# Group norm and depthwise convolution on eight cores: the order of the first three channels, the owner of channel 0's addition and the steps of the left-over columns are changed

**Trace summary.** How to read it: one execution, slowest core, us unless ns; L and a number is a source line. 1 busy time by engine, 2 the same in 40 slices (tenths; PEclk the granted TensorE clock), 3 DMA queues, 4 the chain that set the end, 5 groups by cost and what they waited for, 6 DMA issues and landing times.

```text
span 183.7 us, 5082 instructions; the slowest of 8 cores (182.6 to 183.7 us)
## 1 busy us (share of the span) xinstructions
PE 162.5 (88%) x1940; PEld 153.7 (84%) x1940; DVE 150.5 (82%) x263; ACT 146.0 (79%) x188; POOL 151.0 (82%) x208
## 2 busy tenths in 40 slices
PE   0096979989897899999998999999989999999991
PEld 0042769879896899999998999999989999999990
DVE  6788755899799999999899999999994757575752
ACT  6840288999997799799977987999869879999630
POOL 7899938958999899997969899979597999875440
PEclk9999999999999999999999999999999999999999
DMA  5999999999999999988999589999989548080485
GB/s 138 229 294 355 286 204 316 365 280 301 339 311 289 345 325 203 361 189 240 348 234 374 125 241 271 390 346 277 230 334 300 89 150 263 31 330 10 176 321 206
DMA packets 16779, 47.85 MB, mean 260 GB/s; under 512 B 2462, under 2 KB 3915, under 8 KB 16756
## 3 DMA queue, kind: packets, MB, share of 16 engines
q1 hardware_dynamic: 14097, 43.12, 72.0%
q0 software_dynamic: 1152, 2.77, 9.8%
q10 hardware_dynamic: 1507, 1.64, 2.8%
HBM read 28.05 MB, written 19.47 MB: 259 GB/s over the span
## 4 chain that ended last, share of the span: by engine, by line
PE 57%; DMA 18%; DVE 14%; SPq 6%; issue 2%; ACT 1%; ACTq 1%; DVEq 0%
PE cps L1057 25%; PE tps L1024 18%; DMA xin<-in_x_dram 15%; PE cps L1068 12%; DVE xL L904 5%; SPq L412 4%; DMA bias_strip<-bstrip 3%; DVE bns L850 3%; DVE xin L912 2%; PE tps L1021 1%; PE cps L1061 1%; DVE bns L859 1%; ACT rstrip L760 1%; DVE tmp L893 1%; DVE spread L873 1%
## 5 line engine op out<-in xcount | busy, mean ns | idle before, releaser
L1057 PE MATMUL cps<-band,xT 122*128 122x168 f16 (+1 forms) x864 | 76.2, 232 | 0.7 <-ACT y L730 0.5
L708 ACT ACTIVATE xT<-tps 120x1280 f16<-120x1280 f32 x47 | 58.1, 1237 | 11.6 <-PE tps L1021 11.6
L628 POOL TENSOR_TENSOR xin<-xin,y 128x490 f32<-128x490 f32 x47 | 53.4, 1135 | 14.6 <-DVE xin L912 13.4
L904 DVE TENSOR_TENSOR xL<-tps,xT 120x1152 f16<-120x1152 f32 x47 | 63.2, 1345 | 1.8 <-ACT xT L708 1.8
L1057 PEld LDWEIGHTS cps<-band,xT 122*128 122x128 f16 x864 | 62.5, 97 | 2.0 <-issue 1.0
L1024 PE MATMUL tps<-ident,z 128*120 128x128 f32 x432 | 55.1, 273 | 4.6 <-DVE xL L904 3.2
L1024 PEld LDWEIGHTS tps<-ident,z 128*120 128x120 f32 x432 | 46.7, 137 | 5.7 <-issue 4.6
L700 ACT ACTIVATE z<-xin,norm 128x720 f32<-128x720 f32 x48 | 47.8, 997 | 0.1
L1068 PE MATMUL cps<-band,xL 122*128 122x168 f16 (+1 forms) x432 | 45.9, 232 | 0.0
L912 DVE SCALAR_TENSOR_TENSOR xin<-cps,chan,xin 128x378 f32<-128x378 f32 (+1 forms) x44 | 26.7, 608 | 18.1 <-PE cps L1068 17.7
L850 DVE BATCH_NORM_STATS2 bns<-xin 128x6 f32<-128x448 f32 x63 | 36.1, 610 | 1.0 <-DMA xin<-in_x_dram 1.0
(11 more groups left out here) (91 smaller groups left out, 105.3 us busy)
## 6 DMA issues: line engine op xcount, KB each, us to landing
out_dram<-xin SPq DMA_DIRECT2D x47, 392.0 KB, 11.9
xin<-in_x_dram SPq DMA_DIRECT2D x18, 560.0 KB, 14.9
xin<-in_x_dram SPq DMA_DIRECT2D x18, 476.0 KB, 14.8
xin<-in_x_dram SPq DMA_DIRECT2D x12, 392.0 KB, 9.3
band<-taps_strip POOLq DMA_DIRECT2D x24, 112.5 KB, 7.9
rband<-rest_strip ACTq DMA_DIRECT2D x9, 105.0 KB
out_dram<-xin ACTq DMA_DIRECT2D x1, 392.0 KB, 2.8
rband<-rest_strip SPq DMA_DIRECT2D x3, 105.0 KB
```

The costliest lines, as they stand in the source:

```text
L628: nc.gpsimd.tensor_tensor(xs, xs, y[:, i % 2, :].rearrange("p (r w) -> p r w", w=WIDTHS[1]), ALU.add).then_inc(sum_done, 1)
L708: nc.scalar.activation(xT[0:KP, i % 3, :], tps[0:KP, i % 2, 0:(NT + 1) * P], ACT.Copy).then_inc(hi_ready, 1)
L904: nc.vector.tensor_tensor(xL[0:KP, i % 3, :], tps[0:KP, i % 2, 0:NT * P], xT[0:KP, i % 3, 0:NT * P], ALU.subtract).then_inc(lo_ready, 1)
L1057: nc.tensor.matmul(dst[:, :, col:col + cols], xT[0:KB, i % 3, t * P:(t + 1) * P], mats[part][:, :, off:off + cols], start=(t, part) == (sp ...
```

**Starting point.**

| | before |
|---|---|
| three runs, us | 187.69, 187.81, 186.69 (median 187.69) |
| profiled execution: span of the slowest core, us | 183.7 (other cores 182.6 to 183.1) |
| busy share PE / DVE / ACT / POOL | 88% / 82% / 79% / 82% |
| half 0 added by VectorE (L912) | 0.608 us each |
| window 36 to 50 us: busy PE / DVE / ACT / POOL, us of 14.00 | 13.40 / 12.98 / 13.55 / 11.18 |
| window 50 to 62 us: busy, us of 12.00 | 9.43 / 11.82 / 10.19 / 11.70 |
| window 62 to 175 us: busy, us of 113.00 | 111.30 / 96.04 / 99.71 / 95.76 |
| granted TensorE clock of the core | 1.000 |

**Computes.**

```python
# x: (32, 384, 56, 56) float32
n = group_norm(x, 32 groups of 12 channels, eps=1e-5)       # no scale, no bias
out = (dwconv(n, w77, 3, 3) + dwconv(n, w53, 2, 1) + dwconv(n, w35, 1, 2)
       + dwconv(dwconv(n, w7w, 0, 3), w7h, 3, 0)
       + dwconv(dwconv(n, w5w, 0, 2), w5h, 2, 0)
       + (b77 + b53 + b35))                                  # all depthwise, stride 1
return x + out
```

**Patch.** The first three channels (0, 1, 2) are convolved before the transposes of the channel two ahead, where before it was the first two. `take_second_half` for channels 1 and 2 moves to steps 0 and 1 of ScalarE. Channel 0's second half is added by VectorE, straight out of PSUM, ahead of `low(0, 1)`, so that ScalarE and GpSimd have nothing to do with channel 0's sum. Channel 2 is taken out of `TAKEN`, so VectorE adds its half 0. No statistics are taken in step 0; they are spread over steps 1 to 6, some of them ahead of `low`. The left-over columns of a group's chunk 0 stay at step 8 of the group before, those of chunk 1 move from step 0 to step 11 of the group before, those of chunk 2 from step 4 to step 3. The load of the third chunk's band for group 0 moves behind GpSimd's step 1.

```diff
--- before.py
+++ after.py
@@ -85,13 +85,19 @@
 
 
     N_EARLY = [9, 8, 0, 0]
-    STAT_COUNTS = [[3, 3, 3, 3, 3, 4, 2, 1, 2, 2, 2, 2],
+    STAT_COUNTS = [[0, 3, 4, 3, 3, 3, 5, 1, 2, 2, 2, 2],
                    [2, 2, 2, 2, 2, 1, 1, 1, 2, 2, 2, 1],
                    [2, 2, 2, 2, 2, 2, 1, 0, 0, 0, 0, 0],
                    [0] * CG]
 
 
-    TAKEN = (2, 3, 4, 5, 6)
+    TAKEN = (3, 4, 5, 6)
+
+
+    CONV_FIRST = 3
+    STATS_AHEAD_OF_LOW = {1: 2, 2: 1}
+
+    REST_STEPS = {3: (0, 2), 8: (1, 0), 11: (1, 1)}
 
 
     TRIPLE_AT, SCALE_AT = 6, 7
@@ -263,7 +269,7 @@
 
         def added(n):
 
-            return n - taken(n)
+            return n - taken(n) + (1 if n else 0)
 
         def taken(n):
 
@@ -278,6 +284,13 @@
 
         def last_group(g):
             return g == GROUPS - 1
+
+        def rest_due(g, i):
+
+            if i not in REST_STEPS:
+                return None
+            d, k = REST_STEPS[i]
+            return (g + d, k) if g + d < GROUPS else None
 
         def later(g, i, d):
 
@@ -447,7 +460,7 @@
                 for k in range(NCH):
                     if last_group(g) and k == NCH - 1:
                         for i in range(k * CHUNK, CG - 1):
-                            sp.wait_ge(sum_done, g * CG + i + 1)
+                            sp.wait_ge(sum_done, g * CG + i)
                             store_channel(sp, g, i)
                         continue
                     ahead = k + AHEAD
@@ -455,7 +468,7 @@
                     load_first = (g2, k2) in LOADED_AHEAD_OF_STORE
                     if load_first:
                         load_when_stored(g, k)
-                    wait(sp, sum_done, g * CG + (k + 1) * CHUNK)
+                    wait(sp, sum_done, g * CG + (k + 1) * CHUNK - 1)
                     store(sp, g, k)
                     if g2 < GROUPS and not load_first:
                         load_when_stored(g, k)
@@ -599,7 +612,7 @@
                     pad_rows(0, j * TRIO, (j + 1) * TRIO, side).then_inc(pad_ready, 1)
                 if j == 2:
                     normalise_last(0, 3)
-            load_band(pool, 0, 2)
+                    rest_high(0, 1)
 
             def steps(g):
                 for i in range(CG):
@@ -607,14 +620,15 @@
                     g2, i2, there = later(g, i, 4)
                     if there:
                         normalise_last(g2, i2)
-                        if i2 % CHUNK == 0:
-                            rest_high(g2, i2 // CHUNK)
+                    due = rest_due(g, i)
+                    if due:
+                        rest_high(*due)
                     if i == SCALE_AT and not last_group(g):
                         pad_values(g + 1)
                         pool.wait_ge(values_ready, g + 2)
                         for side in range(2):
                             pads(g + 1, 0, side)
-                    if n < LAST:
+                    if 0 < n < LAST:
                         if n in TAKEN:
                             pool.wait_ge(first_taken, taken(n + 1))
                             xs = x_half(g % XRING, i, 0)
@@ -623,12 +637,16 @@
                             pool.wait_ge(first_added, taken(n + 1))
                         else:
                             pool.wait_ge(half_added, added(n + 1))
-                        pool.wait_ge(y_ready, n + 1)
+                        pool.wait_ge(y_ready, n)
                         xs = x_half(g % XRING, i, 1)
                         nc.gpsimd.tensor_tensor(xs, xs, y[:, i % 2, :].rearrange("p (r w) -> p r w", w=WIDTHS[1]),
                                                 ALU.add).then_inc(sum_done, 1)
-                    if there and i2 % CHUNK == 0:
-                        rest_low(g2, i2 // CHUNK)
+                    if n == 0:
+                        rest_low(0, 1)
+                    if due:
+                        rest_low(*due)
+                    if n == 1:
+                        load_band(pool, 0, 2)
                     if i % CHUNK == 0 and i and not last_group(g):
                         pool.wait_ge(half_done[0], g * CG + i)
                         load_band(pool, g + 1, i // CHUNK - 1)
@@ -726,7 +744,7 @@
 
                 n = g * CG + i
                 act.wait_ge(half_done[1], n + 1)
-                wait(act, sum_done, n - 1)
+                wait(act, sum_done, n - 2)
                 nc.scalar.activation(y[:, i % 2, :].rearrange("p (r w) -> p r w", w=WIDTHS[1]), c_half(1), ACT.Identity,
                                      scale=chan[:, n:n + 1]).then_inc(y_ready, 1)
 
@@ -785,14 +803,15 @@
             nc.scalar.activation(xT[0:KP, 0, 2 * BANK:(NT + 1) * P], tps[0:KP, 0, 2 * BANK:(NT + 1) * P], ACT.Copy).then_inc(rest_hi_ready, 1)
             normalise(0, 2)
             high(0, 1)
-            act.wait_ge(chan_ready, 1)
-            take_second_half(0, 0)
             normalise(0, 3)
             high(0, 2)
 
             def steps(g):
                 for i in range(CG):
-                    if 0 < g * CG + i < LAST:
+                    if g * CG + i < CONV_FIRST - 1:
+                        act.wait_ge(chan_ready, 1)
+                        take_second_half(g, i + 1)
+                    elif CONV_FIRST <= g * CG + i < LAST:
                         take_second_half(g, i)
                     g2, i2, there = later(g, i, 4)
                     if there:
@@ -801,15 +820,14 @@
                         take_first_half(i)
                     if i == SCALE_AT and not last_group(g):
                         standard_deviation(g + 1)
-                    g2, i2, there = later(g, i, 4)
-                    if there and i2 % CHUNK == 0 and i2:
-                        rest_copy(g2, i2 // CHUNK)
+                    due = (0, 1) if g * CG + i == 0 else rest_due(g, i)
+                    if due and due[1]:
+                        rest_copy(*due)
                     g2, i2, there = later(g, i, 3)
                     if there:
                         high(g2, i2)
-                    g2, i2, there = later(g, i, 4)
-                    if there and i2 == 0:
-                        rest_copy(g2, 0)
+                    if due and not due[1]:
+                        rest_copy(*due)
                     if i % CHUNK == 1 and i > CHUNK and not last_group(g):
                         load_rest_and_bias(g + 1, i // CHUNK - 1)
                     if i == 1 and g > 0:
@@ -917,6 +935,8 @@
                 if g * CG + i == LAST:
                     add_half(g, i, 1)
                     dve.wait_ge(half_added, added(LAST) + 1)
+                if g * CG + i == 0:
+                    dve.wait_ge(half_added, 1)
                 add_half(g, i, 0)
 
             dve.wait_ge(weights_loaded, 16)
@@ -974,8 +994,9 @@
                                     ALU.subtract).then_inc(lo_first_ready, 1)
             dve.wait_ge(hi_first_ready, 1)
             nc.vector.tensor_tensor(xL[0:KP, 0, 0:BANK], tps[0:KP, 0, 0:BANK], xT[0:KP, 0, 0:BANK], ALU.subtract).then_inc(lo_ready, 1)
+            dve.wait_ge(chan_ready, 1)
+            add_half(0, 0, 1)
             low(0, 1)
-            dve.wait_ge(chan_ready, 1)
 
             def steps(g):
 
@@ -990,10 +1011,13 @@
                         reciprocal(g + 1)
                         scale_and_shift(g + 1)
                     g2, i2, there = later(g, i, 2)
+                    at = sum(STAT_COUNTS[g][:i])
+                    sooner = STATS_AHEAD_OF_LOW.get(g * CG + i, 0)
+                    for of, p in pieces[at:at + sooner]:
+                        statistics(of, p)
                     if there and (i != TRIPLE_AT or last_group(g)):
                         low(g2, i2)
-                    at = sum(STAT_COUNTS[g][:i])
-                    for of, p in pieces[at:at + STAT_COUNTS[g][i]]:
+                    for of, p in pieces[at + sooner:at + STAT_COUNTS[g][i]]:
                         statistics(of, p)
                         if p >= PER and p % PER == 0:
                             aggregate(of, p // PER - 1)
@@ -1045,8 +1069,10 @@
                 for h in (1, 0):
                     if h == 0:
                         wait_first_half_free(pe, n)
+                    elif n == 1:
+                        pe.wait_ge(half_added, 1)
                     else:
-                        wait(pe, y_ready, n)
+                        wait(pe, y_ready, n - 1)
                     dst = c_rows(h)
                     for t, col, cols, off in spans[h]:
                         if n == 0 and t == T_BANKS:
@@ -1125,7 +1151,7 @@
             def steps(g):
                 for i in range(CG):
                     g2, i2, there = later(g, i, 2)
-                    ahead = there and g * CG + i > 1
+                    ahead = there and g * CG + i >= CONV_FIRST
                     if ahead:
                         transpose(g2, i2)
                     if i % CHUNK == 0:
```

**Effect.** Slower: a run takes 0.57% more time than it did.

The kernel with the change took 187.55 us (median of 20 runs) and the kernel before, timed beside it, 186.69 us (20 runs): ratio 1.0057, 95% interval 1.0034 to 1.0080. It is 0.6% slower, about 1.1 us. Against the 187.69 us from which the forecast counted, that is 188.8 us. Some executions of any kernel take far longer than its others, and the ratios here leave them out, so they are not the quotients of the medians.

The account below looks back on a forecast made before the run. The chain of waits was taken to run through the load of the next group's last chunk, then VectorE's statistics and `low`, not TensorE. Sum: 187.69 - 0.3 (closing) + 0 (left-over steps) = 187.4 us, range 186.3 to 188.6.

Parts of the forecast that it names:

- TensorE's gain would turn into a longer wait: First twelve channels: most of the two microseconds freed on TensorE turns into a longer wait for `low`.
- 2 us were foreseen: TensorE: about 1.4 us of wait gone between conv 1 and conv 2, another 0.72 us before the chunk 2 transpose.
- VectorE would close the statistics 0.3 us sooner: VectorE, some 19.5 us left to do from about 35.3, closes the statistics at about 54.9 instead of 55.2 us.
- everything behind would only be shifted: Behind the statistics' closing, spread, norm and the transposes at 61 us shift by those 0.3 us only.
- the left-over steps would cost about nothing net: Moved left-over steps: stalls of 0 to 0.2 us at up to six places, old one gone at three, net about 0.
- The strongest way to slower that the forecast named: Six moved steps each hold ScalarE until `y` is 0.4 us late: 2.4 us lost, 189.8 us; slower by over 1%: 0.07.

**Why the forecast was wrong.**

**It forecast 0.3 us faster, and the kernel is 1.1 us slower (ratio 1.0057).** The main cause: the change frees 1.4 us on TensorE in the first eight channels, but VectorE's closing of the next group's statistics sets the date of convolution 9, and the change brings that closing no sooner. TensorE's gain turns into a longer wait, and what followed this wait, half clock on four cores and a held `spread` on three, cost more than the shift of the closing itself.

In the traces, counted from the first convolution and as the median of the cores, convolution 9 comes 1.57 us later (31.48 before, 33.05 with the change). Of this 0.68 us are the chain behind the closing: `spread` goes from 24.76 to 25.08 us (0.32 later), the `low` behind `norm` from 28.22 to 28.90 us (0.68 later). The other 0.9 us are the cores on which the clock of TensorE had fallen to 0.50 or VectorE's `spread` was held, six of the eight; on the two cores that escaped both, convolution 9 stands at 32.16 and 32.00 us. At the last convolution 1.37 us are left on the median core and 0.46 on those two. In 15 of the 18 timed executions of the kernel with the change from which the ratio is taken, the slowest core is one with a granted clock as low as on those that fell (0.991 or less), and such cores take 0.9 us longer than the others.

That the closing is the limit is shown by leaving out three statistics pieces of VectorE's list, 1.6 us: convolution 9 came 2.5 us sooner in the kernel with the change and not at all in the kernel before, and the change, 1.13 us behind at convolution 14 with the full list, was 0.87 us ahead. The timed ratio did not follow (1.0033): in the profiled execution three cores, the slowest among them, then lost 1.7 to 2.8 us at the next load. That a later closing without the long wait costs little is shown by putting the left-over steps back: the closing was 0.56 us later than before, TensorE waited 0.39 us for it and not 0.8, no core fell and no `spread` was held, and the time was that of the kernel before (ratio 1.0005, 0.9975 to 1.0036).

**That TensorE's gain would turn into a longer wait: right.** TensorE was 1.39 us early at convolution 7 (2 us were foreseen; convolutions 4 and 5 gave about 0.5 back, waiting for ScalarE).

**That VectorE would close the statistics 0.3 us sooner, at 54.9 instead of 55.2 us: this step failed.** The sum of the list came out right: the cores end the last statistics piece between 54.3 and 55.1 us. The date that it was set against was not typical. The 55.2 us of before came from the slowest core, core 0, where the load for the last chunk landed late; it starts its spread 25.64 us behind its first convolution, the other seven cores 24.25 to 24.85, and they end the last piece between 54.1 and 54.7 us. Six of those seven never waited for a load in these statistics, the other one 0.2 us. Against them the change closes 0.3 us later.

**That everything behind would only be shifted: this failed too, for three reasons.**
- TensorE's wait of 0.8 us for the spread and 0.95 us for `low`, where it was 0.5 us in all, is followed on three cores by half clock, and so it is on a fourth that waited 1.78 and 0.95 us; at half clock the next ten products took 1.56 instead of 0.87 us. The forecast counted a wait on TensorE as free. The Trainium skill says in "TensorE: Matmul & The Clock Gate", section "What's actually happening", that a hardware monitor sets the clock by how busy TensorE has recently been, at 1.2 or 2.4 GHz. The windows agree: TensorE was busy 0.54 of 2 us, then the granted clock was 0.50.
- GpSimd's additions and pad rows now lie elsewhere against VectorE's short instructions. On three cores `spread` took 1.17 us, against 0.34 to 0.46 before and 0.20 on the other five, and the last instruction of `norm` takes 0.68 us on all eight, where it took 0.23 on seven. The Trainium skill, "SBUF — State Buffer", section "SBUF: two separate sides", says that VectorE and GpSimd have one port pair in common, held for a whole instruction by whoever starts first, which touches VectorE instructions in a two-port mode and, against a GpSimd instruction that reads SBUF, those with two SBUF inputs. The row of `spread`, two SBUF inputs, started 0.02 us behind GpSimd's addition and ended with it, agrees.
- On the slowest core of the profiled execution the next load (issued from 50 us on, landed at 84.2) cost another 1.13 us at convolution 17.

With dummy products that kept TensorE busy, and GpSimd's addition ordered behind the spread, the clock and the spread were clean on all cores and the last convolution came 0.6 us sooner, but the timed ratio was 1.0077, with 0.6 us more between the last convolution and the end. So the removal shows those 0.6 us in the trace only.

**That the left-over steps would cost about nothing net: this missed by 0.4 us.** The steps to convolutions 13, 25 and 37 are now 0.34 us longer than the steady 2.99 us, waiting for `y`; before, those to 14, 26 and 38 were longer, by 0.69, 0.21 and 0.21 us. That the sum is the same (from convolution 12 to the last 106.6 us now, 106.7 before) comes of the kernel being late there: on the one core of before that was 1.5 us late, the first of the old places cost 0.22 us and not 0.69. Kernels that differ in the left-over steps alone show 0.4 us more with the new ones: 106.6 against 106.2 us with the rest of the change, 107.1 against 106.7 without it. In time, the rest of the change with the steps put back measured 1.0005 and the steps alone 1.0022; the two together cost 1.0057, and only together did TensorE wait 0.8 us for the spread with cores falling to half clock behind it. The strongest way to slower that the forecast named, ScalarE holding `y` 0.4 us late at six steps, showed at three, at about 0.1 us each more than in the old places.

**The size of the range.** 188.8 us lies just outside 186.3 to 188.6. It was built from one core's chain and from the spread of three timed runs, and had no term for what a longer wait does to the clock.

What stays open: how the 1.1 us of the timed runs divide among the closing, the half clock, the held instructions, the left-over steps and the late load; the count of slow-clocked cores says only that the half clock is on the path in most executions. And the 0.3 us of the closing are not taken apart: with channel 2's half 0 given back to ScalarE the closing came 0.74 us later, not sooner (ratio 1.0083), since ScalarE was as full; channel 0's second half was not tried by itself.

**What to carry to other kernels.**

Before time is moved off one engine, find the date that the next join waits for, on a typical core and not only on the slowest one: a gain ahead of a join that another engine's full list sets is worth nothing, and it becomes an idle stretch that can cost clock. Where two engines' lists are both full, giving work back from one to the other can make both later, as it did here. And leaving out a little of the suspected work, in both versions, tells at once whether the reordering could pay and what limit stands behind the first. A stall that adds up to the same before and after can be two effects that cancel; versions that differ in that one part show it.

**What the runs showed of the hardware.**

- With the change, three cores fell to half clock (1.2 GHz) behind waits of 0.8 and 0.95 us with two short products between them, and one behind 1.78 and 0.95 us; two cores that also waited 1.79 and 0.95 us did not fall, and neither did two that waited 0.8 and 0.95. With 0.39 and 0.95 us (left-over steps put back) no core fell, with 0.6 and 0.95 us (channel 2's half given back) three did. Which core falls is not read from the length of its wait alone.
- Over 18 timed executions the cores with such a fall, mean granted clock 0.991 or less, took 0.9 us longer than the others.
- A VectorE instruction of 36 elements with two SBUF operands took 1.17 us when GpSimd's addition had started 0.01 to 0.03 us ahead of it, and 0.20 us when the two started together or it was ahead; GpSimd's then took 1.20 instead of 1.14 us.
- 22 more products of TensorE in the middle of the program made the stretch behind the last convolution 0.6 us longer, with one more packet of instructions loaded. What it waited for isn't shown.
